# An image tokenizer's stage: strided products one set later, diagonals loaded, five sum buffers, last two convolutions in strips

## What was changed

`conv1` of set s runs in the step of set s+2: its first half behind the depthwise products on TensorE, its second half in front of the third pointwise product. The diagonals come from DRAM, ready made, two sets ahead, and GpSimd only scales two weight arrays once. VectorE's sums have five buffers, not four. The last two convolutions are cut into five strips of output rows; strips 0, 1 and 2 run after the steps of sets 4, 6 and 7, the fourth and fifth after the last set. Scale and bias of the last convolution are folded into its weights and one constant row, so VectorE does nothing in it, and ScalarE copies its sums out. In the last step the depthwise and pointwise products of the unit that TensorE makes alone come first.

```diff
-    ACCS = 4
+    ACCS = 5
+    OUT_X = 5
+    LAST = SETS - 1
+    LATE = 3
+    STRIP = OUT_X * BATCH // 4
+    CONV2_AFTER = {4: 0, 6: 1, 7: 2}
+    CONV2_SET = [2, 4, 5, 8, 9]
...
+            def load_diag(s):
+                if s >= 2:
+                    sp.wait_ge(ring_filled, ring_at["dw", s - 2, 1] + 1)
+                sp.dma_start(diag[:, s % 2], io["img_diag"][s]).then_inc(diag_loaded[s % 2], 16)
+
+            def store_tokens(k):
+                sp.wait_ge(ring_emptied, ring_at["conv3", k] + 1)
+                rows = io["h"].rearrange("(a c f t) d -> a c f t d", a=2, c=2, t=SEQ)
+                for c in range(2):
+                    for a in range(2):
+                        sp.dma_start(rows[a, c, :, k * OUT_X:(k + 1) * OUT_X], tok(k)[:, c, a]).then_inc(h_stored, 16)
...
         @block.gpsimd
-            pool.tensor_tensor(pw_w[:, 0], pw_w[:, 0], pw_w[:, 1], ALU.mult).then_inc(pw_scaled, 1)
-            for s in range(SETS):
-                if s >= 2:
-                    pool.wait_ge(ring_filled, ring_at["dw", s - 2, 1] + 1)
-                pool.tensor_tensor(diag[:, s % 2], eye[:].unsqueeze(1).to_broadcast([128, 9, 64]),
-                                   par[:, s, P_DW:P_DW + 9].unsqueeze(2).to_broadcast([128, 9, 64]), ALU.mult).then_inc(diag_ready, 1)
+            pool.wait_ge(par_loaded, 16 * 5)
+            pool.tensor_tensor(pw_w[:], pw_w[:], pw_scale, ALU.mult).then_inc(weights_scaled, 1)
+            pool.tensor_tensor(w3[:], w3[:], scale3.unsqueeze(1).to_broadcast([128, 4, D]), ALU.mult).then_inc(weights_scaled, 1)
...
         @block.tensor
+            def conv2(k):
+                pe.wait_ge(ring_emptied, ring_at["conv1", CONV2_SET[k], 1] + 1)
+                out = enter("conv2", k)
+                z = z1[:].rearrange("p f (y x) -> p y f x", x=KEPT)
+                for t in range(4):
+                    for a, c in QUADS:
+                        y = 4 * k + t // 2
+                        mm = pe.matmul(out[full_half(c), a, 0:4 * STRIP], w2[full_half(a), t, :],
+                                       z[full_half(a), y:y + 3:2, 16 * c:16 * c + 16, t % 2:t % 2 + 19:2], start=(t == 0), stop=(t == 3))
+                mm.then_inc(ring_filled, 1)
+
+            def conv3(k):
+                pe.wait_ge(ring_emptied, ring_at["conv2", k] + 1)
+                out = enter("conv3", k)
+                for a in range(2):
+                    for t in range(4):
+                        for c in range(2):
+                            mm = pe.matmul(out[0:STRIP, c, a * D:(a + 1) * D], z2[full_half(c), t, a * STRIP:(a + 1) * STRIP],
+                                           w3[full_half(c), t, :], start=(t == 0), stop=(t == 3))
+                mm.then_inc(ring_filled, 1)
...
-            for s in range(SETS + 1):
+            for s in range(SETS):
                 if s >= 1:
                     depthwise(s - 1, 0)
                 if s >= 2:
-                    conv1(s - 2, 1)
+                    conv1(s - 2, 0)
+                if s - 1 in CONV2_AFTER:
+                    conv3(CONV2_AFTER[s - 1])
                 for i in range(UNITS):
+                    if s >= 1 and i == 2:
+                        depthwise(s - 1, 1)
+                        if s >= 2:
+                            conv1(s - 2, 1)
                     if s >= 1:
-                        if i == 2:
-                            depthwise(s - 1, 1)
                         pointwise(s - 1, i)
                     if s + 1 < SETS:
                         conv0(s + 1, i)
-                if s >= 1:
-                    conv1(s - 1, 0)
-            conv1(SETS - 1, 1)
...
+                if s in CONV2_AFTER:
+                    conv2(CONV2_AFTER[s])
+            depthwise(LAST, 0)
+            depthwise(LAST, 1)
+            pointwise(LAST, PE_UNIT)
+            conv1(LAST - 1, 0)
+            pointwise(LAST, 0)
+            pointwise(LAST, 1)
+            conv1(LAST - 1, 1)
+            pointwise(LAST, 2)
+            conv2(LATE)
+            conv1(LAST, 0)
+            conv3(LATE)
+            conv1(LAST, 1)
+            conv2(LATE + 1)
+            conv3(LATE + 1)
```

More of the change, by code:

```diff
@@ L1100 @@
 PE_UNIT = UNITS - 1
+ONES_ROW = (1.0, 16.0)
 def image_stage(nc, io, wait_carrier):
@@ L1116, in image_stage, with enter_pw @@
     ORDER = [(1, 1)] + [(i // 3, i % 3) for i in range(9) if i != 4]
-    ACCS = 4
+    ACCS = 5
+    OUT_X = 5
     QUADS = [(0, 0), (0, 1), (1, 0), (1, 1)]
-    ring_at = {}
+    LAST = SETS - 1
[3 more added lines that the diff above has]
+    CONV2_SET = [2, 4, 5, 8, 9]
+    ring_at, pw_at = {}, {}
     def enter_ring(*use):
         ring_at[use] = len(ring_at)
+    def enter_pw(s, i):
+        pw_at[s, i] = len(pw_at)
     for i in range(UNITS):
@@ L1131, in image_stage @@
         if s >= 2:
-            enter_ring("conv1", s - 2, 1)
+            enter_ring("conv1", s - 2, 0)
+        if s - 1 in CONV2_AFTER:
+            enter_ring("conv3", CONV2_AFTER[s - 1])
         for i in range(UNITS):
@@ L1135, in image_stage @@
                 enter_ring("dw", s - 1, 1)
+                if s >= 2:
+                    enter_ring("conv1", s - 2, 1)
+            if s >= 1:
+                enter_pw(s - 1, i)
             if s + 1 < SETS:
@@ L1138, in image_stage @@
                     enter_ring("conv0", s + 1, i, j)
-        if s >= 1:
[L1140 to L1144, removed]
+        if s in CONV2_AFTER:
+            enter_ring("conv2", CONV2_AFTER[s])
+    for j in range(2):
+        enter_ring("dw", LAST, j)
+    for i in (PE_UNIT, 0, 1, 2):
+        enter_pw(LAST, i)
+    for use in (("conv1", LAST - 1, 0), ("conv1", LAST - 1, 1), ("conv2", LATE), ("conv1", LAST, 0), ("conv3", LATE),
+                ("conv1", LAST, 1), ("conv2", LATE + 1), ("conv3", LATE + 1)):
+        enter_ring(*use)
     with ExitStack() as ctx:
@@ L1160, in image_stage @@
         sb1 = sb("sb1", [128, 2])
-        w2 = sb("w2", [128, 4, 128])
+        w2 = sb("w2", [128, 4, 64])
         sb2 = sb("sb2", [128, 2])
         w3 = sb("w3", [128, 4, D])
-        sb3 = sb("sb3", [128, 2, D])
         par = sb("par", [128, SETS, P_LEN])
-        pw_w = sb("pw_w", [128, 2, SETS, 64])
+        pw_w = sb("pw_w", [128, SETS, 64])
         x = sb("x", [128, 2, UI * XI])
@@ L1176, in image_stage @@
         z1 = sb("z1", [128, BATCH // 2, KEPT * KEPT])
+        z2 = sb("z2", [128, 4, 2 * STRIP])
+        early_tok = sb("tok", [STRIP, 2, 2, D])
+        last_tok = y1[0:STRIP, 0, 0:4 * D].rearrange("p (c a d) -> p c a d", c=2, a=2)
+        pw_scale = taps[:, 0].rearrange("p t n -> p (t n)")[:, 0:SETS * 64].rearrange("p (s n) -> p s n", s=SETS)
+        scale3 = taps[:, 1].rearrange("p t n -> p (t n)")[:, 0:D]
         ring = ps("ring", [128, 2, 2, 512])
         y2 = ps("y2", [128, 4, 512])
-        tok = y0[0:4 * IMG_LEN].rearrange("p a u n -> p (a u n)")[:, 0:16 * D].rearrange("p (n d) -> p n d", d=D)
-        scaled = acc[0:4 * IMG_LEN].rearrange("p a n -> p (a n)")[:, 0:4 * D].rearrange("p (n d) -> p n d", d=D)
-        z2 = taps[:].rearrange("p b t n -> p (b t n)")[:, 0:4 * 32 * IMG_LEN].rearrange("p (t n) -> p t n", t=4)
         x_loaded = [sem(f"x_loaded_{b}") for b in range(2)]
@@ L1189, in image_stage @@
         odd_pads_set = sem("odd_pads_set")
-        pw_scaled = sem("pw_scaled")
-        diag_ready = sem("diag_ready")
+        weights_scaled = sem("weights_scaled")
+        diag_loaded = [sem("diag_loaded_even"), sem("diag_loaded_odd")]
         ring_filled = sem("ring_filled")
@@ L1201, in image_stage, with tok @@
         cols_loaded = [sem("cols_loaded_0"), sem("cols_loaded_1")]
[L1202 to L1206, removed]
         h_stored = sem("h_stored")
+        def tok(k):
+            return last_tok if k == LATE + 1 else early_tok[:]
         def half(h):
@@ L1230, in split_x @@
             return view.rearrange("p y g (e d) -> p g y e d", d=4)
-        def last_ps(n):
-            return y2[0:4 * IMG_LEN, n % 4, 0:D]
         block = ctx.enter_context(nc.Block())
@@ L1249, in store_taps @@
             def store_taps(s, b):
-                sp.wait_ge(taps_ready, pw_at(s, 2 * b + 1) + 1)
+                sp.wait_ge(taps_ready, max(pw_at[s, 2 * b], pw_at[s, 2 * b + 1]) + 1)
                 for h in range(2):
@@ L1264, in swap @@
                 if s >= 1:
-                    sp.wait_ge(pw_done, pw_at(s - 1, PE_UNIT) + 1)
+                    sp.wait_ge(pw_done, pw_at[s - 1, PE_UNIT] + 1)
                 for h in range(2):
                     sp.dma_start(y0_swapped[half(h)], y0[half(1 - h), s % 2, PE_UNIT]).then_inc(y0_swap_done, 16)
+            def load_diag(s):
[8 more added lines that the diff above has]
+                        sp.dma_start(rows[a, c, :, k * OUT_X:(k + 1) * OUT_X], tok(k)[:, c, a]).then_inc(h_stored, 16)
             load_x(0)
@@ L1272, in _ @@
             load_x(1)
-            for dst, name in ((par, "img_par"), (pw_w, "img_pw"), (eye, "img_eye")):
```

(113 more changed lines are left out.)

1 line of the change is left out of this document (removed).

## The program it belongs to

```python
# x: 64 images, 3 x 84 x 84
x = gelu(bn(conv(x, w0, 1, 1), s0, b0))              # 3 -> 12 channels, 3x3
x = region_layer_dw(x, wdw, sdw, bdw, wpw, spw, bpw) # 7x7 regions of 12x12 pixels, each with weights of its own:
#   y = gelu(bn(depthwise 3x3)); y = bn(pointwise 12 -> 12); x = y + x
x = gelu(x)
x = gelu(bn(conv(x, w1, 4, 0), s1, b1))              # 4x4 stride 4, 12 -> 48 channels
x = gelu(bn(conv(x, w2, 2, 0), s2, b2))              # 2x2 stride 2, 48 -> 48
x = bn(conv(x, w3, 2, 0), s3, b3)                    # 2x2 stride 2, 48 -> 192
return x.reshape(B, E, Hp * Wp).transpose(0, 2, 1)   # 25 tokens of 192 per image
```

## Baseline

| what | value |
|---|---|
| median of 3 runs | 2325.55 us (2318.05 to 2340.95) |
| the profiled execution's own time; its span | 2334.22 us; 2332.4 us |
| granted TensorE clock, mean | 0.907 of full speed |
| busy over the span: TensorE, VectorE, ScalarE, GpSimd | 85%, 48%, 40%, 22% |
| VectorE's products of the first set end | 57.7 us |
| VectorE's products of the tenth set end | 461.3 us |
| `conv2` starts; `conv3` starts | 516.0 us; 538.5 us |
| first load of the text stage is issued | 556.6 us |
| from 241 to 286 us (45 us): TensorE, VectorE, ScalarE busy | 38.2, 33.5, 21.1 us |
| the same stretch: granted clock; DMA engines' share | 0.85; 0.59 |

### Profiler output for the unedited kernel

How to read it: one execution, slowest core, us unless ns; L and a number is a source line. 1 busy time by engine, 2 the same in 40 slices (tenths; PEclk the granted TensorE clock), 3 DMA queues, 4 the chain that set the end, 5 groups by cost and what they waited for, 6 DMA issues and landing times. The chain is left out here.

```text
span 2332.4 us, 41348 instructions
## 1 busy us (share of the span) xinstructions
PE 1974.0 (85%) x14530; PEld 1515.5 (65%) x14530; DVE 1110.4 (48%) x2191; ACT 931.9 (40%) x1795; POOL 524.7 (22%) x414
## 2 busy tenths in 40 slices
PE   8887888765999999648999999999999635989888
PEld 4454455333445454337888888888898535979888
DVE  6976677703666666524444444444444340112111
ACT  2544444331323232154655555565554212323232
POOL 1333222202100100001222222222222372222223
PEclk9898889787999999868999999999999656999899
DMA  5566656532000000132222222222222123542432
GB/s 126 131 156 160 164 123 158 140 96 63 11 19 13 6 13 6 23 124 70 65 66 68 70 62 61 70 71 60 68 64 62 35 73 85 125 108 48 107 78 42
DMA packets 141265, 180.19 MB, mean 77 GB/s; under 512 B 15596, under 2 KB 113904, under 8 KB 138594
## 3 DMA queue, kind: packets, MB, share of 16 engines
q1 hardware_dynamic: 126022, 164.86, 26.5%
q0 software_dynamic: 15104, 13.58, 3.7%
HBM read 169.77 MB, written 63.08 MB: 100 GB/s over the span
## 5 line engine op out<-in xcount | busy, mean ns | idle before, releaser
L1543 DVE SCALAR_TENSOR_TENSOR img_sb_acc<-img_sb_y,img_sb_par,img_sb_acc 128x1152 f32<-128x1152 f32 x240 | 319.8, 1412 | 0.0
L2007 PE MATMUL moe_ps_up_ps<-moe_sb_xT,moe_sb_up_w 96*128 96x128 f32 x1536 | 204.0, 295 | 38.1 <-DMA moe_sb_up_b<-in_up_b 37.2
L730 POOL TENSOR_TENSOR att_sb_v_rows<-att_sb_v_rows,att_sb_v_b 114x768 f32<-114x768 f32 x64 | 117.2, 1831 | 512.1 <-DMA att_sb_v_rows<-v_dram 512.1
L2007 PEld LDWEIGHTS moe_ps_up_ps<-moe_sb_xT,moe_sb_up_w 96*128 96x128 f32 x1536 | 198.2, 209 | 44.2 <-issue 38.7
L2054 ACT ACTIVATE moe_sb_hidden<-moe_ps_up_ps,moe_sb_up_b 128x128 f32<-128x128 f32 x384 | 113.7, 367 | 251.6 <-PE moe_ps_up_ps L2007 251.6
L902 ACT ACTIVATE att_sb_big<-att_ps_ring_ps,att_sb_qk_b 128x228 f32<-128x228 f32 x256 | 169.3, 697 | 91.4 <-PE att_ps_ring_ps L781 91.2
L781 PE MATMUL att_ps_ring_ps<-att_sb_xnT_high,att_sb_qkv_w_high 128*128 128x228 f32 x768 | 194.8, 278 | 0.0
L781 PE MATMUL att_ps_ring_ps<-att_sb_xnT_high,att_sb_qkv_w_low 128*128 128x228 f32 x768 | 176.8, 312 | 17.5 <-ACT att_sb_big L902 7.3
L255 PE MATMUL txt_ps_ring_ps<-txt_sb_xnT,txt_sb_in_w 96*96 96x512 f32 x384 | 179.6, 614 | 11.3 <-DVE txt_sb_conv L383 9.3
L1311 POOL TENSOR_TENSOR img_sb_diag<-img_sb_eye,img_sb_par 128x576 f32<-128x576 f32 x10 | 118.3, 11829 | 289.3 <-PE img_ps_ring L1342 289.3
L1383 PE MATMUL img_ps_ring<-img_sb_cols,img_sb_w 96*64 96x360 f32 x320 | 91.2, 744 | 90.6 <-DMA img_sb_cols<-img_taps_dram 90.6
(11 more groups left out here) (180 smaller groups left out, 3727.5 us busy)
## 6 DMA issues: line engine op xcount, KB each, us to landing
moe_sb_down<-in_down_w SPq DMA_DIRECT2D x64, 672.0 KB
moe_sb_up_w<-in_up_w SPq DMA_DIRECT2D x64, 576.0 KB
v_dram<-att_sb_v_tok SPq DMA_DIRECT2D x96, 228.0 KB
att_sb_v_rows<-v_dram SPq DMA_DIRECT2D x64, 342.0 KB
img_taps_dram<-img_sb_taps SPq DMA_DIRECT2D x40, 540.0 KB, 6.8
img_sb_cols<-img_taps_dram SPq DMA_DIRECT2D x40, 540.0 KB, 6.5
img_sb_x<-in_img_x SPq DMA_DIRECT2D x80, 236.2 KB, 4.3
img_sb_y_swapped<-img_sb_y SPq DMA_DIRECT2D x20, 341.7 KB, 8.7
```

The costliest lines, as they stand in the source:

```text
L730: pool.tensor_tensor(v_rows[:, j % 2], v_rows[:, j % 2], v_b[:], ALU.add).then_inc(v_ready, 1)
L1543: done = dve.scalar_tensor_tensor(out, src, w, out, ALU.mult, ALU.add)
L2007: mm = pe.matmul(up_ps[:, (i % 2) * 2 + b, (m - b * HB) * SLOT:(m - b * HB + 1) * SLOT], up_w[:, i % 2, h, m * 128:(m + 1) * 128], xT[:, i ...
```

## Forecast, written ahead of the run

The image stage was taken to be bound by a loop of waits, not one engine. VectorE ending 65 us earlier, plus 43 from the tail, minus 2 for loads, gave 106 us less: 2219 us, 8 times in 10 between 2192 and 2256.

## Measured

Faster: a run takes 4.7% less time than it did.

The kernel took 2217.73 us in the median of 4 runs (2216.55 to 2219.94), against 2325.69 us for the kernel before, also of 4 runs; the ratio is 0.9529, with a 95% interval of 0.948 to 0.9578. That is 108.0 us less by the medians, where 106 us were forecast, and faster as forecast. The profiled execution took 2219.94 us with a span of 2217.8 us. That of the kernel before took 2334.22 us, 8.5 us over its median, so the two profiles differ by a little more than the medians.

A forecast was written before the change was run, and what follows sets the result against it.

The forecast's parts named there:

- the main mechanism: Image stage: TensorE waits 90.6 us for conv1's columns, ScalarE stands behind that eviction, and VectorE waits 95.2 us for sum buffers.
- both waits: Image loop: TensorE's 90.6 us for conv1's columns and VectorE's 95.2 us for a sum buffer should nearly vanish.
- a silent GpSimd: Image loop: with GpSimd silent, VectorE needs 1.334 us a pass, at most 36.0 us for 27 passes.
- That price: VectorE's products in the image loop: 1.334 us a pass, given that GpSimd is silent.
- 36.5 us a set: Image loop: VectorE's and TensorE's work with hand-overs takes 36.5 us per set over nine sets, where it took 44.8 us.
- 8 us for the strips in it: Image loop: the strips of the last convolutions moved into it add some 8 us in all.
- the forecast's bound of 36.0 us: VectorE's work per set in the image loop: at most 36.0 us for 27 passes at 1.334 us.
- The tail: From VectorE's end to the text stage's first load: some 52 us in place of 95, 43 less.
- the lead of the unit that TensorE makes alone: Image stage's tail: unit 3 is done ahead, leaving three pointwise products, the last DRAM round trip and one conv1, some 52 us.
- The 2 us for the added loads at the start: Kernel start: the added loads cost about 2 us, taken off the gain.
- The way to a slower end: Image loop: crowded DMA queue, late inputs, sets stay at 45 us, strips add 14 us, 2340 us; slower by over 1%: 0.02.

## Review

### Why the prediction was right, and where a step of it failed

The time was right (2219 us forecast, 2217.73 us measured), and so was the main mechanism. Several terms were not, and that the sum came so near is partly luck: the loop gained 5 us more than its terms said and the tail 4 us less.

The main cause. Before, TensorE and ScalarE, which work in program order, stood at the strided convolution (`conv1`) until its columns were back from DRAM (90.6 us of waits on TensorE), and VectorE waited 95.2 us for ScalarE to empty a sum buffer. With that convolution one set later and the diagonals loaded ready made, and nothing else of the change, nine sets of VectorE's products took 314.1 us in place of 403.6 us, and the time fell to 0.9565 of the kernel before (0.9526 to 0.9603); the whole change stands at 0.9529. With all of the change the nine sets take longer, 331.2 us, by the strips among them, and what follows them is shorter.

- The forecast said that one move, the convolution one set later, makes both waits nearly vanish. This held for TensorE's wait for columns and failed for VectorE's. With that move alone the former fell from 90.6 to 15.4 us and the nine sets took 347.7 us, but TensorE waited 31.4 us for diagonals that GpSimd had not finished, and VectorE still waited 40.3 us. Loading the diagonals alone gained nothing (ratio 1.0026, interval 1.0004 to 1.0049); with both, the waits for diagonals are gone. The two parts need each other, and the forecast counted the second only as a silent GpSimd that lets VectorE run at 1.334 us a pass.
- That price was right and its condition was not: 24 passes took 31.98 us in every set of the kernel before too, with a product of GpSimd under way or not. There it is GpSimd that gives way.
- The fifth sum buffer looked like the cure for a wait that names a buffer. Alone it changed nothing (ratio 1.0004, interval 0.9987 to 1.0021). On the loop without the columns' waits it can be worth at most the 6.5 us of waits that four buffers left there; that was not run by itself.
- The loop was put at 36.5 us a set plus 8 us for the strips in it, 336.5 us, and took 331.2 us. Both terms missed and nearly cancelled. A set takes 34.1 us, VectorE's own work (24 passes in 31.98 us and three first passes of 0.76 us, which the forecast's bound of 36.0 us priced like the others); TensorE keeps up, since the convolution runs in 2.64 us and not in 4.50 us when TensorE has not stood idle ahead of it. The strips cost 24.3 us and not 8: with all of them behind the last set the nine sets took 306.9 us.
- Where the strips' excess lies: 10.5 us came from the order of a store. ScalarE waited once, 11.4 us, for the single token buffer, which is free only when its store is done, and that store stood last in the queue's order of a set; put first, the nine sets took 320.7 us. The other 13.8 us are near the strips' own products on TensorE, 15.6 us; no run shows that they are this work.
- The tail was put at 52 us and took 56.4 us, 39.0 us less than before where 43 were forecast. By the forecast, the shorter work behind the last strided convolution gives some 23 us of this, and the lead of the unit that TensorE makes alone the rest. Measured, the time behind that convolution fell by 27.0 us, from 41.6 to 14.6 us, and the time ahead of it by only 12.0 us; the convolution one set later and the loaded diagonals alone already took 12.4 us off the tail (82.9 us in place of 95.3), so no run shows a gain from the unit's lead. The gain behind the convolution is that of cutting the last convolutions into strips, so that only one strip is left behind it, and of the work taken out of them; how much each gives was not run. It is not that of moving strips into the loop: with all five strips in the tail it took 61.1 us, as the first three fill TensorE's waits for the last columns, and the last two products of the strided convolution then run in 2.64 us each, at a granted clock of 1.00, in place of 4.70 and 3.91 us at 0.55 and 0.66. The change would have been faster without the strips in the loop, at 0.9442 of the kernel before in place of 0.9529.
- The 2 us for the added loads at the start were not seen: VectorE's first set ended at 57.4 us, 57.7 us before. The forecast also took them off twice, once by starting the nine sets at 60 us and once in the sum.
- The way to a slower end did not happen, though its premise did: the DMA engines' share rose from 0.59 to 0.84 and the rate from 144 to 210 GB/s in stretches of the loop, but TensorE's weight loads waited only 0.3 us for the images' input, and for no diagonal.

What stays open: with diagonals loaded alone the nine sets took 6.5 us more than before (one profile of each), and no run tells why.

### What to carry to other kernels

When engines work in program order, look for the instruction at which two of them stand, and move it to where its data have long been there; a wait that names a buffer may only show who comes late to empty it. Before closing a gap, ask which engine lives in it: here GpSimd finished its work in VectorE's idle time, and the gap could be closed in full only together with that work's removal. Work moved out of a tail into a loop that already fills its engine (TensorE, busy for 35.2 of 36 us here) can cost its full price there, while in the tail it may fit into a wait, and keep the clock up as it did here; and a single buffer that is freed by a store must have that store early in its queue's order.

### What was not expected of the hardware

GpSimd's product for one diagonal, 128 x 576 elements with two inputs in SBUF, took 1.13 us at the start, when VectorE was mostly idle (two in 2.26 us), and 12.7 to 22.4 us in the loop of the kernel before. There it always ended about 1 us into VectorE's next gap, as GpSimd's timeline and then VectorE's show, both of the kernel before:

```profile
120.26 12.74 POOL L1311 TENSOR_TENSOR img_sb_diag<-img_sb_eye,img_sb_par 128x576 f32<-128x576 f32 x1 [25.69 <-PE img_ps_ring L1342]
```

```profile
99.29 31.98 DVE L1543 SCALAR_TENSOR_TENSOR img_sb_acc<-img_sb_y,img_sb_par,img_sb_acc 128x1152 f32<-128x1152 f32 x24
131.19 0.81 DVE L1540 TENSOR_SCALAR img_sb_acc<-img_sb_y,img_sb_par 128x1152 f32<-128x1152 f32 x1
142.83 0.82 DVE L1540 TENSOR_SCALAR img_sb_acc<-img_sb_y,img_sb_par 128x1152 f32<-128x1152 f32 x1 [10.83 <-ACT img_sb_y L1449]
```

VectorE goes idle at 132.0 us and the diagonal is done at 133.0 us. With the convolution moved alone the gap came only every second set, and two diagonals took 55.6 to 58.3 us. VectorE's passes in the loop did not slow down. At the start it was once the other way: a first pass of VectorE that began while GpSimd's second product ran took 1.61 us, and the next such pass 0.82 us.

```profile
12.35 2.26 POOL L1311 TENSOR_TENSOR img_sb_diag<-img_sb_eye,img_sb_par 128x576 f32<-128x576 f32 x2
```

```profile
13.61 1.61 DVE L1540 TENSOR_SCALAR img_sb_acc<-img_sb_y,img_sb_par 128x1152 f32<-128x1152 f32 x1 [6.68 <-ACT img_sb_y L1441]
```

The Trainium skill, in "SBUF — State Buffer", section "Who interferes with whom", states that a VectorE instruction with two inputs in SBUF contends with a GpSimd instruction that reads SBUF, over a pair of ports that one of them holds as an exclusive lock. The trace agrees as far as GpSimd's product in the loop never ended before VectorE paused; it stayed open over the whole unbroken run of VectorE's instructions, not over one of 1.33 us.

The granted clock was 0.85 in the stretch from 241 to 286 us of the kernel before, where TensorE stood idle for 4.7 us ahead of a `conv1` that then took 4.50 us, at a granted clock of 0.58 over these 4.50 us. Without idle time, at a granted clock of 1.00, the same 16 matmuls took 2.64 us. The Trainium skill, in "TensorE: Matmul & The Clock Gate", section "What's actually happening", gives two levels, 1.2 GHz when idle and 2.4 GHz when busy. The trace agrees: the ratio of the two durations, 1.7, would be 2 for a `conv1` wholly at the lower level, and 4.50 us at 0.58 of the full clock are 2.6 us at full clock.
